# Two of four softmax divisions of a channel attention take new places in GpSimd's program

**Profiler page.** How to read it: one execution, slowest core, us unless ns; L and a number is a source line. 1 busy time by engine, 2 the same in 40 slices (tenths; PEclk the granted TensorE clock), 3 DMA queues, 4 the chain that set the end, 5 groups by cost and what they waited for, 6 DMA issues and landing times. The chain is left out here.

```text
span 1124.3 us, 20665 instructions
## 1 busy us (share of the span) xinstructions
PE 981.3 (87%) x7358; PEld 441.2 (39%) x7388; DVE 819.7 (73%) x1262; ACT 693.0 (62%) x1517; POOL 458.1 (41%) x663
## 2 busy tenths in 40 slices
PE   6698969999999899987889999899879997887993
PEld 3344512222222222223344455444445454454541
DVE  8988879999999789865756745685767645754553
ACT  6699728898889688892316725672466456642440
POOL 4600524776765555113621324132645441142550
PEclk9899969999999899999999999999799998988996
DMA  5030142454356545406202012601059402023438
GB/s 192 11 104 1 29 149 74 135 164 147 118 164 165 155 152 166 130 32 139 80 6 58 16 38 80 129 19 39 9 104 147 79 15 81 1 76 100 132 105 299
DMA packets 91802, 108.04 MB, mean 96 GB/s; under 512 B 16675, under 2 KB 69046, under 8 KB 90678
## 3 DMA queue, kind: packets, MB, share of 16 engines
q1 hardware_dynamic: 72166, 74.70, 23.4%
q0 software_dynamic: 19536, 32.03, 10.9%
HBM read 75.57 MB, written 38.20 MB: 101 GB/s over the span
## 5 line engine op out<-in xcount | busy, mean ns | idle before, releaser
L754 DVE TENSOR_REDUCE maxima<-score_ps 128x2 f32<-128x1024 f32 x256 | 298.5, 1221 | 33.7 <-PE score_ps L792 33.2
L870 ACT ACTIVATE exp<-score_t_ps 128x512 f32<-128x512 f32 x512 | 278.4, 598 | 55.4 <-PE score_t_ps L810 45.2
L835 PE MATMUL mix_ps<-exp,weights_then_stacks 128*32 128x256 f32 x2048 | 174.7, 414 | 10.4 <-ACT mixed L884 10.4
L792 PE MATMUL score_ps<-weights_then_stacks 48*128 48x512 f16 x512 | 102.9, 398 | 11.3 <-DVE maxima L754 7.0
L810 PE MATMUL score_t_ps<-weights_then_stacks 49*128 49x512 f16 x512 | 102.1, 394 | 9.3 <-DMA weights_then_stacks<-maxima_rows 6.0
L1926 ACT ACTIVATE probs<-masked,max 128x128 f32<-128x128 f32 x256 | 98.9, 390 | 11.4 <-DVE max L1366 9.8
L835 PEld LDWEIGHTS mix_ps<-exp,weights_then_stacks 128*32 128x32 f32 x2048 | 56.9, 149 | 108.3 <-issue 52.4
L1912 ACT ACTIVATE silu<-bank 128x512 f32<-128x512 f32 x44 | 26.2, 596 | 89.0 <-PE bank L1640 89.0
L400 PE MATMUL nf_acc<-w_step,w_diag 128*128 128x512 bf16 (+1 forms) x264 | 61.0, 385 | 15.5 <-POOL w_diag L271 9.9
L1665 PE MATMUL bank<-w3T,tile_rows 128*128 128x512 bf16 x248 | 69.8, 379 | 0.9 <-issue 0.7
L810 PEld LDWEIGHTS score_t_ps<-weights_then_stacks 49*128 49x128 f16 x512 | 25.5, 93 | 113.2 <-ACT exp L870 80.0
(11 more groups left out here) (244 smaller groups left out, 2013.8 us busy)
## 6 DMA issues: line engine op xcount, KB each, us to landing
weights_then_stacks<-pieces_dram SPq DMA_DIRECT2D x128, 96.0 KB, 2.3
mix_dram<-mixed SPq DMA_DIRECT2D x32, 256.0 KB, 2.4
pieces_dram<-tile_rows POOLq DMA_DIRECT2D x28, 256.0 KB, 2.9
experts<-in_e_w POOLq DMA_DIRECT2D x24, 256.0 KB, 5.1
w1T<-sorted_dram SPq DMA_DIRECT2D x39, 129.0 KB, 2.2
weights_then_stacks<-in_ctx_v SPq DMA_DIRECT2D x16, 256.0 KB, 3.5
experts<-mix_dram SPq DMA_DIRECT2D x4, 1024.0 KB
experts<-inv_sums_dram SPq DMA_DIRECT2D x4, 1024.0 KB
```

The source lines that it names most:

```text
L754: dve.tensor_reduce(both, sps[s % 2][:, :, :], AX, ALU.max).then_inc(s_used, 1)
L792: ins = pe.matmul(sps[s % 2][:, a, :], qs[g % 4][rows, hh, t * P:(t + 1) * P], ks[g % 4][rows, hh, :], start=True, stop=True)
L835: ins = pe.matmul(mix_ps[32 * j:32 * j + 2 * R, cols], vt[b % 2][:, t, :, 4 * (g % 2) + j], ex[2 * t + j % 2][:, j // 2, cols], start=(r = ...
L870: act.activation(ex[s][:, a, :], stp[u % BANKS][:, :], ACT.Exp, scale=0.25).then_inc(st_used, 1)
```

**Timings so far.**

| what | value |
|---|---|
| time, median of 3 runs | 1126.01 us (1121.23 to 1126.54) |
| the profiled execution's own time | 1126.1 us |
| span of the profile | 1124.3 us |
| TensorE matmul busy | 981.3 us (87%) |
| VectorE busy | 819.7 us (73%) |
| ScalarE busy | 693.0 us (62%) |
| GpSimd busy | 458.1 us (41%) |
| the four divisions (line L1001) | 16 instructions, 1.273 us each in the middle |

**Computes.**

```python
x = x + tanh(g_xattn[0]) * L0_xattn(layernorm(x), ctx, ctx)     # channel attention
x = x + tanh(g_ffn[0])   * L0_ffn(layernorm(x), w1, w2, w3)     # gated layer, called the first layer below
x = x + tanh(g_xattn[1]) * L1_xattn(layernorm(x), ctx, ctx)     # causal attention
x = x + tanh(g_ffn[1])   * L1_ffn(layernorm(x), ...)            # mixture of experts

def L0_xattn(q, k, v):                        # 8 heads over the channels
    qk = einsum('bdm,bdn->bmn', qh, kh) * scale
    sm = softmax(qk, axis=-1)                 # = exp / sum of exp
    return einsum('bmn,bcn->bcm', sm, vh)

def L0_ffn(x, w1, w2, w3):
    h = silu(einsum('bsd,fd->bsf', x, w1)) * einsum('bsd,fd->bsf', x, w2)
    return einsum('bsf,df->bsd', h, w3)
```

**Patch.** The division of group 1 moves from behind `lo` of chunk 1 of the first layer to the end of GpSimd's program in the channel stage. There it waits for two transfers of its group (mixtures and inverse sums) in place of three, and VectorE's `first_x` of group 1 waits for the third transfer, the input x, itself. The division of group 2 moves from behind `lo` of chunk 6 to behind `lo` of chunk 5, ahead of the `rsqrt` of group 1's last tile.

```diff
@@ channel stage, GpSimd
             tokens.divide(pool, 0)
             for t in range(tokens.TT):
                 tokens.norm.rsqrt(pool, 0, t)
+            tokens.divide(pool, 1)
@@ divide
         _, ol, sl = self.bufs[g]
-        pool.wait_ge(self.arrived(g), 48 * max((g + 1) // 2, 1))
+
+        pool.wait_ge(self.arrived(g), 32 if g == 1 else 48 * max((g + 1) // 2, 1))
         for t in range(self.TT):
             pool.tensor_tensor(ol[:, t, :], ol[:, t, :], sl[:, t, :], ALU.mult).then_inc(self.divided, 1)
@@ first_x
         dve.wait_ge(self.divided, g * self.TT + (t + 1))
+        if g == 1:
+            dve.wait_ge(self.arrived(g), 48)
         dve.scalar_tensor_tensor(out=xl[:, t, :], in0=ol[:, t, :], scalar=self.T["gates"][:, 0:1],
@@ first layer of group 0, GpSimd
             for c in range(F0):
                 lo(0, c)
-                if c in (1, 6):
-                    first.divide(pool, 1 + c // 6)
+                if c == 5:
+                    first.divide(pool, 2)
                 if 2 <= c < 6:
                     first.norm.rsqrt(pool, 1, c - 2)
```

**Outcome.** Change in run time: +0.39%.

The changed kernel took 1130.2 us (median of 20 runs, 1123.36 to 1137.11), the kernel before 1125.82 us (median of 20, 1120.53 to 1130.37). The ratio is 1.0039 with a 95% interval of 1.0022 to 1.0057: slower by 4.4 us, between 2.5 and 6.4 us. That is above the predicted range, which ended at 1128.0.

A forecast was written before the change was run, and what follows sets the result against it. The prediction took TensorE to set the pace in the first layer of group 0, back to back except for two stalls. It summed -3.1 - 3.1 + 4.8, about -1.5 us, to 1124.5 us, range 1120.3 to 1128.0.

The forecast's parts named there:

- The division of group 1 is free: End of the channel stage: GpSimd sits idle for 17.48 us, and a division takes 4.98 us there, costing nothing.
- a stall of 3.13 us: First layer of group 0: TensorE's first stall, released late by VectorE's SiLU behind `first_x`; it goes, -3.13 us.
- The second stall of 3.12 us: First layer of group 0: TensorE's second stall goes because `first_x` of group 2 finds its division done, -3.12 us.
- The new stall: One chunk earlier than before: group 2's division (4.98 us), less some 0.2 us of slack, stalls TensorE about 4.8 us.
- The failed step: Sum for group 2's earlier division: -3.1 - 3.1 + 4.8, about -1.5 us, with no wait for its transfers.
- the way to a slower kernel: Group 2's transfers, wanted some 6.5 us earlier, land late: stall grows by up to 6.5 us, time about 1131.
- the 0.5% to which it gave a chance of 0.85: Whole kernel: time within 0.5% of before, chance 0.85; faster by over 0.5% 0.11, slower by over 0.5% 0.04.

**Why the prediction was wrong.**

The prediction was 1124.5 us, 1.5 us faster than before; the kernel became 4.4 us slower. The main cause is the division of group 2 at its new place in GpSimd's program: ahead of the `rsqrt` of group 1's last tile, and at a time when its operands had not landed. The layer norm's `normal` waits for that `rsqrt`, the SiLU of chunk 7 stands behind `normal`, and TensorE waits for the SiLU: it stood 8.35 us ahead of chunk 8. With the `rsqrt` put ahead of the division and nothing else changed, the ratio to the kernel before was 0.9980 (0.9958 to 1.0001) in place of 1.0039 (1.0022 to 1.0057).

- **The division of group 1 is free and takes a stall of 3.13 us away: right.** It ran in GpSimd's idle time at the end of the channel stage. With this half of the change alone the kernel was 3.3 us faster (0.9971, 0.9949 to 0.9994).
- **The second stall of 3.12 us goes, and a new one comes one chunk earlier, because VectorE's `normal` waits for an `rsqrt` behind the division: right.** The new stall was put at 4.8 us; without the wait for the transfer it is 8.35 - 3.39 = 4.96 us, and 4.97 us with the move of group 2's division alone.
- **The failed step: the sum took the operands of group 2 to be there when wanted.** The division waited 3.39 us for x. The prediction named this as the way to a slower kernel and gave it about 1131 us, but put it at nothing in the sum, and its range ended at 1128.0. The measured +0.39% is within the 0.5% to which it gave a chance of 0.85, a span that takes in gains and losses alike. What the trace of before had said is only that x had landed when its division began, at 547.06; the change wanted it 6.5 us earlier. The load right behind x in the queue, the v of the next stage, is in that trace with its landing: issued at 518.66, landed 27.4 us later, at 546.1, which is 5.6 us behind the 540.5 at which the division was to begin. x itself has no landing there, so this was a warning and not a proof. As a check, with x taken out of the division's wait, it waited 1.54 us for the inverse sums ahead of x, the stall was 6.51 us, and the ratio was 1.0014 (0.9996 to 1.0031), an interval that overlaps with the changed kernel's. The lines of the kernel before, from the timeline and from the list of loads (size, us from issue to landing):

```profile
518.66 0.51 SPq L1160 DMA_DIRECT2D v_ctx<-in_ctx  x1
...
v_ctx<-in_ctx SPq DMA_DIRECT2D x1, 1024.0 KB, 27.4
```

- **A term that was missing: the clock.** In the profiled execution of before the granted clock was full behind the stalls of 3.1 us; behind the stall of 8.35 us it averaged 0.60, and the two products of chunk 8 took 5.49 us instead of 3.46, 2.03 us lost. How much of that belongs to the change is not shown: with the early division of group 1 alone a stall of 3.44 us was followed by a loss of 2.76 us. A run with unused products in the stall did not settle how far the loss can be avoided.

Put together, -3.13 - 3.12 + 8.35 + 2.03 = +4.1 us, which is inside the measured 2.5 to 6.4 us. That closeness is in part luck: the terms come from one execution of each kernel, and the wait and the clock differ between executions.

Why x is late: the token stage begins with loads of 1 MB each for x of group 1, mixtures, inverse sums and x of group 2, and the last of them landed 30.1 us after the first was issued (30.1 to 31.0 in the five executions whose division waited for x with the queue as it was). With the loads behind x held back it still took 28.6 us, so it is mostly these four transfers' own time. In that run the 16 DMA engines were busy only 0.51 of the time from 12.5 to 22.5 us after the first issue; why the loads ran no faster stays open. The Trainium skill's page "DMA: Bandwidth & Descriptors", section "Bandwidth", lists 6.15 us for 1 MB issued from GpSimd; four in a row would by an estimate from that take 24.6 us and be there at 531.7, before the 533.8 at which the division was free to begin. These are issued by the sync engine, and here the measurement decides: x was not there before 537.17.

The wait is not a fixed price. x lands some 30 us after the token stage begins, so a first layer that begins quickly waits longer: 5.95 us where chunk 0 took 3.53 us at full clock (with the unused products added, x landing 31.0 us after the first issue), 3.39 where it took 5.21 (30.1).

**What to carry to other kernels.**

Where an in-order engine takes an instruction earlier, list what stands behind it in its program and whose chain that feeds: 0.8 us of small work behind a 5 us division held up the busiest engine, and exchanging the two was worth about 0.6% (1.0039 against 0.9980). A trace that shows no wait for a transfer gives only the latest time at which it had landed; before wanting it earlier, look for the landing of its neighbours in the queue. To a stall of TensorE add what its clock may lose behind it: here nothing behind three stalls of 3.1 us, 1.3 to 2.8 us on the next two products behind seven of 2.57 to 8.35 us.

**What the runs showed of the hardware.**

- VectorE and GpSimd hinder each other: a pair of `first_x` took 3.40 to 3.42 us beside a running division and 1.41 us without one, and the four instructions of a division took 5.82 to 5.85 us beside `first_x` and 4.92 or 4.93 us in the stall, with VectorE idle. The Trainium skill's page "SBUF — State Buffer", section "Who interferes with whom", says that a VectorE instruction with two inputs in SBUF contends with a GpSimd instruction that reads SBUF; the trace agrees, with these numbers.
- The granted clock does not follow the length of the idle time alone: behind stalls of 3.12 us the next eight products took 1.90 us at full clock in the kernel before, behind 3.44 us (with the early division of group 1 alone) and 2.57 us (with the `rsqrt` ahead) they took 3.59 and 3.44 us. At the start of the token stage, behind the same 3.34 or 3.35 us of idle time, the first eight took from 1.89 to 3.57 us.
